# Row sums of attention exponentials: four matmul groups per chunk, or one block of four rounds

**Profiler page.** One profiled execution on the slowest core, in us unless ns is written; L12 is line 12 of the kernel. 1 busy time (PEld: TensorE's weight loads), 2 busy tenths in 40 slices (PEclk: granted clock), 3 DMA queues, 4 the chain that ended last, 5 costly groups with the idle time before them and its releaser, 6 DMA issues.

```text
span 6724.3 us, 84936 instructions; the slowest of 8 cores (6717.1 to 6724.3 us)
## 1 busy us (share of the span) xinstructions
PE 6518.2 (97%) x31494; PEld 2904.4 (43%) x32128; DVE 2042.5 (30%) x2874; ACT 1838.9 (27%) x1946; POOL 363.2 (5%) x509
## 2 busy tenths in 40 slices
PE   5999999999999999899999999999999999999998
PEld 2444444444444444344444444444444444444443
DVE  2555555555555555312021021021021021021001
ACT  1555555555555554220110110110110110110110
POOL 0000000000000002100100100100100100100000
PEclk9999999999999999999999999999999999999999
DMA  7444444564444314444644644644644644644544
GB/s 118 58 57 58 59 64 64 86 90 57 58 57 57 55 26 157 137 153 158 221 154 151 225 151 153 219 154 152 221 152 154 219 153 153 218 152 153 178 151 135
DMA packets 221514, 871.89 MB, mean 130 GB/s; under 512 B 27841, under 2 KB 44354, under 8 KB 208450
## 3 DMA queue, kind: packets, MB, share of 16 engines
q1 hardware_dynamic: 187058, 638.86, 29.2%
q0 software_dynamic: 34064, 227.57, 20.1%
HBM read 958.60 MB, written 125.83 MB: 161 GB/s over the span
## 4 chain that ended last, share of the span: by engine, by line
PE 93%; DMA 3%; issue 1%; another core or an unknown queue 1%; DVE 1%; POOL 1%; ACT 0%; DVEq 0%; ACTq 0%; POOLq 0%; SPq 0%
PE d_acc L506 31%; PE d_acc L566 25%; PE a_psA L447 13%; PE b_psS L394 7%; PE a_psB L447 6%; PE b_psO L408 6%; PE b_psM L416 2%; DMA d_ring<-w1u_b 2%; DMA d_piece<-obr 1%; POOL d_buf L280 0%; PE d_acc L517 0%; PE a_psB L463 0%; PE a_psB L426 0%; PE a_psB L427 0%
## 5 line engine op out<-in xcount | busy, mean ns | idle before, releaser
L506 PE MATMUL d_acc<-d_ring,d_h 128*128 128x512 bf16 x8268 | 1825.0, 379 | 33.9 <-DVE d_buf L787 21.1
L566 PE MATMUL d_acc<-d_x1T,d_ring 128*128 128x512 bf16 x8030 | 1764.8, 379 | 28.5 <-DMA d_ring<-w1u_b 17.7
L629 ACT ACTIVATE b_pt<-b_psS,c_negsh 128x1024 bf16<-128x1024 f32 x1024 | 1139.9, 1114 | 1161.8 <-PE b_psS L394 1161.2
L506 PEld LDWEIGHTS d_acc<-d_ring,d_h 128*128 128x128 bf16 x8448 | 824.0, 98 | 1008.2 <-issue 27.9
L566 PEld LDWEIGHTS d_acc<-d_x1T,d_ring 128*128 128x128 bf16 x8192 | 800.9, 98 | 990.9 <-issue 29.4
L447 PE MATMUL a_psA<-a_xt,a_w 128*128 128x512 bf16 x4090 | 1008.5, 380 | 73.7 <-DMA c_idb<-idb 69.0
L684 ACT ACTIVATE d_h<-d_acc,c_b 128x512 bf16<-128x512 f32 x512 | 352.0, 687 | 1941.2 <-PE d_acc L566 1941.1
L447 PEld LDWEIGHTS a_psA<-a_xt,a_w 128*128 128x128 bf16 x4096 | 400.3, 98 | 558.6 <-issue 98.0
L408 PE MATMUL b_psO<-b_pt,a_V 128*128 128x512 bf16 x2012 | 601.7, 379 | 4.8 <-DVE b_osb L721 2.7
L394 PE MATMUL b_psS<-a_qT,a_kT 128*128 128x512 bf16 x1931 | 588.1, 381 | 18.6 <-issue 18.6
L839 DVE SCALAR_TENSOR_TENSOR d_buf<-d_acc,c_wgt,d_buf 128x512 f32<-128x512 f32 x128 | 96.0, 751 | 1522.8 <-PE d_acc L506 1512.3
(11 more groups left out here) (72 smaller groups left out, 2441.5 us busy)
## 6 DMA issues: line engine op xcount, KB each, us to landing
d_ring<-w1u_b SPq DMA_DIRECT2D x512, 512.0 KB, 3.7
d_ring<-w2u_b SPq DMA_DIRECT2D x512, 512.0 KB, 3.5
d_ring<-wou_b SPq DMA_DIRECT2D x128, 512.0 KB, 3.7
w1u_b<-w1u POOLq DMA_DIRECT2D x64, 512.0 KB, 27.5
w2u_b<-w2u POOLq DMA_DIRECT2D x64, 512.0 KB, 27.3
d_buf<-xres POOLq DMA_DIRECT2D x32, 1024.0 KB, 18.6
yt<-d_buf POOLq DMA_DIRECT2D x32, 1024.0 KB, 11.6
a_w<-wqu POOLq DMA_DIRECT2D x32, 512.0 KB, 7.1
```

What stands on the lines that cost most here:

```text
L506: mm = pe.matmul(bank[t][:], lhs[:, i * 4 + kk, t * 128:(t + 1) * 128], ring[:, u % NR, kk * 512:(kk + 1) * 512], start=(i == 0 and kk == ...
L566: mm = pe.matmul(bank[jf % 4][:], ring[:, u % NR, ck * 128:(ck + 1) * 128], x1T[:, ck, :], start=(ck == 0), stop=(ck == NCK - 1))
L629: act.activation(pt[:, v % 6, :], psS[v % 2][:], AF.Exp, bias=negshift[:, n % 2:n % 2 + 1], scale=1.0).then_inc(expd, 1)
```

**Old kernel.**

| what | value |
|---|---|
| time, median of 3 (lowest) | 6727.76 us (6725.93) |
| profiled execution, its own time | 6725.88 us |
| span of the profiled core | 6724.3 us |
| TensorE busy, share of span | 6518.2 us, 97% |
| ScalarE, VectorE busy | 27%, 30% |
| row sums' share of the chain that ended last (L416) | 2% |
| granted TensorE clock, mean of the core | 0.996 |

**Task.**

```python
q = (x @ q_w.T + q_b)...; k = ...; v = ...        # 16 heads of 128, S = 2048, D = 2048
q = apply_rope(q); k = apply_rope(k)
attn = jnp.einsum('bhqd,bhkd->bhqk', q, k) * scaling
probs = jax.nn.softmax(attn, axis=-1)             # the row sums divide here
out = jnp.einsum('bhqk,bhkd->bhqd', probs, v)
x = _layernorm(x + out @ out_w.T + out_b)
x = _layernorm(x + _L0_ffn_ref(x, ...))           # 2048 -> 8192 -> 2048, gelu, router weight
```

**Patch.** The value product of each step is issued as before. The row sums are no longer issued as four matmuls after every second step, but as 16 after the eighth step: rounds of four, one matmul per column group. The ring `pt` grows from six tiles to ten, and an exponential that reuses a tile waits until the chunk that last read it has had its sums.

```diff
-            pt = at("b_pt", [128, 6, 1024], BF16)
+            pt = at("b_pt", [128, NP, 1024], BF16)      # NP = 10
...
                 for hf in range(2):
                     j = 2 * g + hf
-                    mm = pe.matmul(psO[:], V[:, n % 2, j, :], pt[:, v % 6, hf * 512:(hf + 1) * 512],
+                    mm = pe.matmul(psO[:], V[:, n % 2, j, :], pt[:, v % NP, hf * 512:(hf + 1) * 512],
                                    start=(j == 0), stop=(j == 15))
-                if g % 2:
-                    if g == 1 and u:
+                if g == 7:
+                    if u:
                         pe.wait_ge(sum_lo, u)
-                    for i in range(4):
-                        vi = v - 1 + i // 2
+                    for j in range(16):
+                        i, vi = j % 4, 8 * u + j // 2
                         mm = pe.matmul(psM[32 * i:32 * i + 32, :], ones32[:],
-                                       pt[:, vi % 6, (i % 2) * 512:(i % 2 + 1) * 512],
-                                       start=(g == 1), stop=(g == 7), tile_position=(0, 32 * i))
+                                       pt[:, vi % NP, (j % 2) * 512:(j % 2 + 1) * 512],
+                                       start=(j < 4), stop=(j >= 12), tile_position=(0, 32 * i))
                 mm.then_inc(pv, 1)
...
                 act.wait_ge(s_mm, v + 1)
-                if v >= 6:
-                    act.wait_ge(pv, v - 4)
-                act.activation(pt[:, v % 6, :], psS[v % 2][:], AF.Exp, ...)
+                if v >= NP:
+                    act.wait_ge(pv, 8 * ((v - NP) // 8 + 1))
+                act.activation(pt[:, v % NP, :], psS[v % 2][:], AF.Exp, ...)
```

More of the change, by code:

```diff
@@ L24 @@
 NH = BL * H
+NP = 10
 NR = 6
@@ L626, in exps @@
                 act.wait_ge(s_mm, v + 1)
-                if v >= 6:
-                    act.wait_ge(pv, v - 4)
-                act.activation(pt[:, v % 6, :], psS[v % 2][:], AF.Exp, bias=negshift[:, n % 2:n % 2 + 1],
+                if v >= NP:
+                    act.wait_ge(pv, 8 * ((v - NP) // 8 + 1))
+                act.activation(pt[:, v % NP, :], psS[v % 2][:], AF.Exp, bias=negshift[:, n % 2:n % 2 + 1],
                                scale=1.0).then_inc(expd, 1)
```

**After the run.** The kernel now needs 1.1% less time.

The change makes the kernel faster by 1.1%: the ratio of after to before is 0.9894, with a 95% interval of 0.987 to 0.9917. The profiled execution took 6645.28 us against 6725.88 us before, 80.6 us less.

The account below looks back on a forecast made before the run. The prediction took TensorE to bound the kernel during attention. It took 79 us of saved edges over 128 chunks, less 5 us for weight loads, off the kernel's time, giving 6653 us, range 6638 to 6695.

Parts of the forecast that it names:

- TensorE sets the pace, so what its stream saves, the kernel gains: During attention TensorE is busy 2268.92 of 2300 us; ScalarE waits 1161.2 us for scores, so time TensorE loses is gained.
- four groups cost 1.68 us per chunk, one block 1.06, a gain of 0.62 and of 79 us over 128 chunks: Row sums on TensorE: edges paid once, 0.2 us, plus four slots of 0.215 us, instead of four places.
- the price of a group: Four row sums between value product and scores on TensorE: 0.85 us with them, 0.43 without, so 0.42 us.
- weight loads between rounds may not hide fully, 5 us off: Inside the block of 16 sums, weight loads between rounds may stay partly exposed; 5 us taken off the gain.
- A change within 2%: Whole kernel: time within 2% of before, chance 0.95; faster by over 2% had 0.01, slower 0.04.
- the longer block may cost the last four chunks, which have no projections, 1 us each: Last four attention chunks, where no projections fill in: the longer block may cost about 1 us each.
- waiting for a whole chunk's sums costs the exponentials nothing, given ten tiles: ScalarE's exponentials: the sums' signal stands in TensorE's order ahead of the scores they also need, adding nothing.
- VectorE's copies: Copies starting after the sums' signal: claimed to stand as far ahead of their readers as before; no cost given.
- the strongest way to slower: Block of sums: each matmul takes its own slot, 3.64 us per chunk, 1.96 more, about 6980 us; slower had chance 0.04.
- The other way to no gain: Block of sums: each round keeps its full edge cost, so nothing changes; no separate chance given.

**Why the prediction was right, and where it missed.**

**The main cause.** Before, TensorE left its full width four times in each of the 128 chunks to make four row sums side by side in 32-column groups, and came back. Each such excursion costs about 0.44 us, of which only 0.22 us is the products' own streaming; the other 0.22 us is the edges, 0.10 us on the way in, 0.11 us on the way out and some 0.01 us behind that. Putting all 16 sums in one block pays the edges once instead of four times and saves three times 0.22 us per chunk. The period of a chunk fell by 0.66 us (19.67 to 19.01), which over the 124 chunks with projections beside them is 82 us; the measured gain is 80.6 us (6725.88 to 6645.28), a ratio of 0.9894 with an interval of 0.987 to 0.9917. That the edges are the change of width, and neither the number of products nor the insertion, two runs show: with one full-width product in each of the four places the edges vanished (0.21 us a place; the cores took 6608 to 6614 us instead of 6712 to 6722), and with one column-tiled product instead of four they stayed whole (0.42 us up to the scores, 6716.73 us). What fills an edge, a drain of the engine or a weight load that starts late, stays open. With two blocks of two rounds the gain was 53 us, two thirds of the full one, as two of three saved pairs of edges should give.

**Predicted: TensorE sets the pace, so what its stream saves, the kernel gains.** Right. Core by core the stage ended 79.8 to 81.5 us earlier, and the rest took 4090.98 us against 4089.87.

**Predicted: four groups cost 1.68 us per chunk, one block 1.06, a gain of 0.62 and of 79 us over 128 chunks.** Right in kind, too low in size: the step that missed is the price of a group. It was taken from one pair of distances, up to the scores (0.85 - 0.43 = 0.42 us). Read up to the product behind the scores the same places give 1.30 - 0.86 = 0.44 us, so four cost 1.76 us and not 1.68; the block measured 1.08 us and not 1.06. The chunk's period, the better ruler, fell by 0.66 us, which over 124 chunks is 82 us and not 79.

**Predicted: weight loads between rounds may not hide fully, 5 us off.** Wrong, and the largest miss in the sum. Rounds follow at the pitch of a full matmul: the 16 products span 1.05 us, which is three steps of some 0.22 us and one product's 0.38 us. Nothing was to be taken off. With it the sum was 6727 - 79 + 5 = 6653 us; with 82 us and nothing off it would have been 6645 us. All three comparable times (6645.28, 6647.7 and 6673.13 us) lie in the range of 6638 to 6695 us, and the two lower ones lie below the forecast by about what these two terms were off. A change within 2%, which was given 0.95, is what came.

**Predicted: the longer block may cost the last four chunks, which have no projections, 1 us each.** This missed as well, by being too careful, though it was not in the sum of 6653 us. Their period was 10.34 us before and 10.37 us after. But neither do these chunks gain, so the sum should have run over 124 chunks, not 128. TensorE's wait for VectorE to copy the value product out is there before and after (0.67 us). In between, after the change, the exponentials run back to back, six in 6.14 us, and TensorE's scores start 0.57 us after the value product instead of 0.43, so what the missing excursions free goes into keeping the exponentials' pace. The timelines of TensorE and ScalarE, after:

```profile
2517.31 0.59 PE L409 MATMUL b_psO<-b_pt,a_V 128*128 128x512 bf16 x2
2517.88 0.59 PE L395 MATMUL b_psS<-a_qT,a_kT 128*128 128x512 bf16 x2
...
2525.99 6.14 ACT L631 ACTIVATE b_pt<-b_psS,c_negsh 128x1024 bf16<-128x1024 f32 x6 [0.60 <-PE b_psS L395]
```

**Predicted: waiting for a whole chunk's sums costs the exponentials nothing, given ten tiles.** Right. Among ScalarE's waits after the change there is none for the sums, and its wait for scores fell from 1161.2 to 1074.5 us. The same held for VectorE's copies, which start after the same signal: TensorE waited for them before the averaging product for 1.1 us in all before and 1.4 us after. Ten tiles alone, with the sums in four groups, took 6723.49 us against 6720.41 to 6724.05 us: the ring neither helps nor hurts, it buys the freedom to defer.

**Named as the strongest way to slower: rounds that reuse the same column groups don't overlap, about 6980 us.** This didn't happen: the four rounds followed each other every 0.22 us. Even with the 16 products ordered group by group, four in a row into the same columns, the kernel took 6643.4 us and the block 1.10 us. The other way to no gain, each round keeping its own edges, didn't happen either: one round cost 0.42 us, two 0.64 us and four 1.08 us.

**What to carry to other kernels.**

Where TensorE sets the pace, count how often it changes its tiling, not only how many columns it streams: here each excursion cost some 0.2 us beyond its products, the same for one product as for sixteen, and collecting them was worth 1.1% of the kernel. Such a cost doesn't stand in the busy share, as the profile's row of a matmul runs on past the start of the next (0.38 us long, 0.215 us apart): TensorE showed 2268.92 of 2300 us busy before and 2268.23 after. Find it by the distance between starts with and without the operation, and by idle time before weight loads. Check first what deferring needs (tiles that live longer), and that the consumer of the freed tiles waits for nothing that stands later in the pacing engine's order than what it needs anyway.

**What the runs showed of the hardware that was not expected.**

- Sixteen column-tiled products issued as four in a row for each column group take as long as in rounds of one for each group, 1.10 against 1.08 us. The likely reason is that products of different column groups don't wait for each other in program order; a record doesn't name its group, so this is not shown.
- A 128 x 32 weight load in front of every product hides completely once TensorE is in the column tiling: rounds follow every 0.22 us, the pitch of full-width products.
- One column-tiled product between full-width ones costs 0.42 us up to the next start, as much as four side by side, and twice the 0.21 us of a full-width product in its place.
